# Layer 1 of a four-layer graph network: running row maxima, low parts of the probabilities on GpSimd, unit sums finished by VectorE and TensorE

**Profiler page.** The page is one execution under the profiler, slowest core; times in us unless marked ns, Lnnn a source line. Parts: engine busy times, 40 slices in busy tenths (PEclk is TensorE's granted clock), DMA queues, the critical chain, the costliest instruction groups (busy, mean ns, idle before and its releaser), DMA issues.

```text
span 264.4 us, 4986 instructions; the slowest of 8 cores (258.7 to 264.4 us)
## 1 busy us (share of the span) xinstructions
PE 209.8 (79%) x1701; PEld 140.5 (53%) x1723; DVE 199.7 (76%) x556; ACT 106.1 (40%) x161; POOL 119.9 (45%) x132
## 2 busy tenths in 40 slices
PE   6865989997886989879885896994696595978783
PEld 6442667663322344545543764552595492847672
DVE  3888965766787666999999646787989409849892
ACT  1453663420362233656452253303446421216541
POOL 5730321714152454668947363255858601028550
PEclk9999999999995556999999577999889859579999
DMA  5994000011121100000000000000000000000011
GB/s 130 298 307 123 0 2 2 0 27 48 49 51 47 26 0 2 0 2 2 1 2 0 2 0 2 0 1 2 0 0 0 4 0 1 0 0 2 0 43 40
DMA packets 8473, 8.08 MB, mean 31 GB/s; under 512 B 2048, under 2 KB 7424, under 8 KB 8448
## 3 DMA queue, kind: packets, MB, share of 16 engines
q1 hardware_dynamic: 8448, 7.75, 10.5%
HBM read 5.65 MB, written 0.52 MB: 23 GB/s over the span
## 4 chain that ended last, share of the span: by engine, by line
PE 40%; DVE 26%; issue 16%; POOL 11%; ACT 4%; DMA 1%; POOLq 1%; DVEq 0%; ACTq 0%
POOL adj_sb L1329 10%; DVE junk L1068 8%; DVE p_lo L1084 5%; PE bank L587 5%; PE bank L545 4%; PE bank L736 4%; PE bank L586 4%; PE bank L506 3%; PE bank L516 3%; PE bank L624 2%; PE bank L725 2%; DVE hn L939 2%; PE bank L570 1%; DVE stats L921 1%; PE bank L603 1%
## 5 line engine op out<-in xcount | busy, mean ns | idle before, releaser
L1281 POOL TENSOR_TENSOR p_lo<-p 128x704 f16<-128x704 f32 (+1 forms) x35 | 48.4, 1400 | 42.8 <-ACT p L823 42.6
L1068 DVE CUSTOM_DVE_ANT_0 junk<-bank,mask_a 128x512 bf16<-128x512 f32 x80 | 52.4, 683 | 15.9 <-PE bank L545 13.1
L823 ACT ACTIVATE p<-bank 128x1024 f32<-128x1024 f32 (+1 forms) x48 | 42.3, 882 | 49.0 <-PE bank L587 36.3
L725 PE MATMUL bank<-v,adj_sb 128*128 128x129 f32 x256 | 37.0, 297 | 10.9 <-ACT adj_sb L848 9.6
L1329 POOL TENSOR_TENSOR adj_sb<-adj_sb,mask_t 128x512 f32<-128x512 f32 x27 | 31.1, 1174 | 25.4 <-DVE adj_sb L1166 25.2
L725 PEld LDWEIGHTS bank<-v,adj_sb 128*128 128x128 f32 x256 | 33.3, 206 | 14.0 <-issue 8.3
L1084 DVE TENSOR_TENSOR p_lo<-p 128x320 f16<-128x320 f32 (+2 forms) x42 | 34.5, 826 | 3.7 <-ACT p L823 3.7
L848 ACT ACTIVATE adj_sb<-adj_sb,s_slope 128x512 f32<-128x512 f32 x32 | 22.8, 720 | 23.3 <-POOL adj_sb L1329 21.8
L587 PE MATMUL bank<-st_q,st_k 97*128 97x512 f16 x64 | 28.3, 443 | 4.1 <-issue 1.5
L1166 DVE SCALAR_TENSOR_TENSOR adj_sb<-adj_sb,s_rise,bank 128x512 f32<-128x512 f32 x32 | 22.7, 739 | 6.2 <-ACT adj_sb L866 6.1
L586 PE MATMUL bank<-mask_t,ident_b 128*128 128x512 bf16 x52 | 22.8, 438 | 3.4 <-issue 3.4
(11 more groups left out here) (149 smaller groups left out, 381.2 us busy)
## 6 DMA issues: line engine op xcount, KB each, us to landing
adj_sb<-in_adj SPq DMA_DIRECT2D x8, 512.0 KB, 10.6
x_sb<-in_x SPq DMA_DIRECT2D x2, 256.0 KB, 3.5
st_k<-high SPq DMA_DIRECT2D x16, 32.0 KB, 1.9
st_q<-high SPq DMA_DIRECT2D x16, 32.0 KB, 1.9
out<-x_sb SPq DMA_DIRECT2D x2, 256.0 KB, 2.3
w_v<-in_v SPq DMA_DIRECT2D x4, 64.0 KB, 7.1
st_k<-low SPq DMA_DIRECT2D x8, 32.0 KB, 1.9
st_q<-low SPq DMA_DIRECT2D x8, 32.0 KB, 1.8
```

Of the source, the lines that this page charges most:

```text
L725: last = pe.matmul(bank[:, bk, col:col + VW], p_gat[:, s % 4, tile_cols(n)], values[:, kt], start=first, stop=(kt == T - 1), skip_group_ch ...
L823: act.activation(p32[:, at, 0:width], flat, ACT.Exp, scale=scale).then_inc(exp_done, 1)
L1068: dve.tensor_tensor_reduce(junk[:, nth("S1", layer, u, t, kh) % WK], bk, mask_a[:, hf * HT + t, cols_of(kh)], 1.0, -3.0e38, ALU.add, ALU.m ...
L1281: pool.tensor_tensor(p_lo[:, at, cols], p32[:, at, cols], p_hi[:, at, cols], ALU.subtract)\
```

**Starting point.**

- time, median of 3: 264.7 us (263.3 to 266.29)
- profiled execution, its own time: 266.21 us
- its span on the slowest core: 264.4 us (cores 258.7 to 264.4)
- busy: PE, DVE, ACT, POOL: 209.8, 199.7, 106.1, 119.9 us
- chain that ended last, by engine: PE 40%, DVE 26%, issue 16%, POOL 11%, ACT 4%

**Reference program.**

```python
h = jnp.maximum(_layernorm(x, axis=-1), 0.0)
x = x + _L0_gnn_ref(h, adj, Ws, Wt, Wc)              # softmax over masked scores, one head of 64 features
h = jnp.maximum(_layernorm(x, axis=-1), 0.0)
# layer 1
Q, K, V = proj(Wq), proj(Wk), proj(Wv)               # 4 heads of 32
scores = jnp.einsum('bhnd,bhmd->bhnm', Q, K) / np.sqrt(HEAD_DIM)
scores = jnp.where(adj, scores, -jnp.inf)
attn = jax.nn.softmax(scores, axis=-1)
out = jnp.einsum('bhnm,bhmd->bhnd', attn, V).transpose(0, 2, 1, 3).reshape(b, n, 128)
x = x + out @ Wo.T + bo
# layers 2 and 3: graph attention with additive scores
```

**Patch.**

1. The reduction of the second key half starts from the first half's maximum and writes the unit's maximum as f16, scaled by 1/SHIFT; the MX items go. ScalarE negates and adds the bias when it copies the row.
2. In layer 1 GpSimd forms the whole low part (1024 columns) of steps 0 to 28, where it had 704 columns and VectorE 320. Steps 29 to 31 stay with VectorE.
3. At the end of a unit VectorE takes the reciprocal and scales both parts of the sums straight from PSUM; ScalarE's copy and GpSimd's add and multiply go. TensorE adds the two parts while it turns the rows, with 8 f32 matmuls by the identity where there were 4 transposes.
4. S1_RATE is 2.25 in place of 2.0; S1 items of a unit come by key half, and an M item no longer waits for the rate.

```diff
-S1_RATE = 2.0
+S1_RATE = 2.25
-DVE_COLS1 = 320
 ALL_DVE1 = 29
+AW = 2 * (DH + 1)
...
-        scores = [x for t in range(HT) for x in s1(1, u, t, 0, 1)]
-        waiting += scores[0:1] + [("M", 1, u - 1)] + scores[1:] + [("MX", 1, u)]
+        scores = [x for kh in range(2) for t in range(HT) for x in s1(1, u, t, kh)]
+        waiting += scores[0:1] + [("M", 1, u - 1)] + scores[1:]
...
-        while owed >= 1 and waiting:
+        while waiting and (owed >= 1 or waiting[0][0] == "M"):
...
-    if s >= ALL_DVE1:
-        return slice(0, 2 * HALF) if vector else None
-    return slice(0, DVE_COLS1) if vector else slice(DVE_COLS1, 2 * HALF)
+    return slice(0, 2 * HALF) if (s >= ALL_DVE1) == vector else None
...
-                    pe.wait_ge(acc1_out, u)
-                at, width = place(1, s, PLACES), 2 * DH + 1
+                    pe.wait_ge(o_ready, u)
+                at, width = place(1, s, PLACES), AW
...
-                    last = pe.transpose(bk[:, tile_cols(n)], o[:, n], ident_f[:])
+                    for part in range(2):
+                        last = pe.matmul(bk[:, tile_cols(n)], o[:, n, part], ident_f[:], start=(n == 0 and part == 0),
+                                         stop=(n == HT - 1 and part == 1), skip_group_check=True)
...
-                act.activation(dst[row, cols], bk[row], ACT.Copy).then_inc(m_row, 1)
-
-            def unit_sums(u):
-
-                act.wait_ge(av_done, nth("AV", 1, u * HT + HT - 1))
-                if u > 0:
-                    act.wait_ge(o_ready, u)
-                act.activation(acc1[:].rearrange("p t c -> p (t c)"), bank[:, ACC1_BANK, 0:HT * (2 * DH + 1)], ACT.Copy)\
-                    .then_inc(acc1_out, 1)
+                unit = SPLIT ** 2 * (1.0 if layer == 0 else float(np.sqrt(DH)))
+                act.activation(dst[row, cols], bk[row], ACT.Copy, scale=-1.0, bias=PBIAS * unit / SHIFT).then_inc(m_row, 1)
...
+                if kh == 0:
+                    least, dst = -3.0e38, mx_half[:, layer, u, t:t + 1]
+                else:
+                    dve.wait_ge(s1_done, nth("S1", layer, u, t, 0))
+                    least, dst = mx_half[:, layer, u, t:t + 1], mx[:, layer, u, t:t + 1]
                 dve.tensor_tensor_reduce(junk[:, nth("S1", layer, u, t, kh) % WK], bk, mask_a[:, hf * HT + t, cols_of(kh)],
-                                         1.0, -3.0e38, ALU.add, ALU.max, mx_half[:, u, kh, t:t + 1]).then_inc(s1_done, 1)
-
-            def negate_maxima(layer, u):
-
-                last_s1 = max(nth("S1", layer, u, t, kh) for t in range(HT) for kh in range(2))
-                unit = SPLIT ** 2 * (1.0 if layer == 0 else float(np.sqrt(DH)))
-                dve.wait_ge(s1_done, last_s1)
-                dve.tensor_tensor(mx[:, u], mx_half[:, u, 0], mx_half[:, u, 1], ALU.max).then_inc(mx_s, 1)
-                dve.wait_ge(mx_s, nth("MX", layer, u))
-                dve.tensor_scalar(mneg[:, u], mx[:, u], -1.0 / SHIFT, PBIAS * unit / SHIFT, ALU.mult, ALU.add)\
-                    .then_inc(mneg_ready, 1)
+                                         1.0 / SHIFT, least, ALU.add, ALU.max, dst).then_inc(s1_done, 1)
...
-            def unit_denominators(u):
-
-                if u > 0:
-                    dve.wait_ge(o_ready, u)
-                dve.wait_ge(acc1_out, u + 1)
-                dve.reciprocal(rec[:].unsqueeze(2), acc1[:, :, DH:DH + 1]).then_inc(rec1_s, 1)
+            def head_rows(u):
+
+                hf, h = divmod(u, HEADS)
+                sums = bank[:, ACC1_BANK, 0:HT * AW].rearrange("p (t s c) -> p t s c", t=HT, s=2)
+                dve.wait_ge(av_done, nth("AV", 1, u * HT + HT - 1))
+                dve.reciprocal(rec[:].unsqueeze(2), sums[:, :, 0, DH:DH + 1]).then_inc(rec1_s, 1)
+                if h == 0 and hf == 1:
+                    dve.wait_ge(ot_ready, nth("OT", 0))
+                dve.wait_ge(rec1_s, u + 1)
+                each = rec[:].unsqueeze(2).unsqueeze(3).to_broadcast([P, HT, 2, DH])
+                dve.tensor_tensor(o[:, :, :, h * DH:(h + 1) * DH], sums[:, :, :, 0:DH], each, ALU.mult).then_inc(o_ready, 1)
...
-            def head_rows(u):
-
-                hf, h = divmod(u, HEADS)
-                pool.wait_ge(rec1_s, u + 1)
-                if h == 0 and hf == 1:
-                    pool.wait_ge(ot_ready, nth("OT", 0))
-                pool.tensor_tensor(o_sum[:], acc1[:, :, 0:DH], acc1[:, :, DH + 1:], ALU.add).then_inc(osum_s, 1)
-                pool.wait_ge(osum_s, u + 1)
-                pool.tensor_tensor(o[:, :, h * DH:(h + 1) * DH], o_sum[:], rec[:].unsqueeze(2).to_broadcast([P, HT, DH]),
-                                   ALU.mult).then_inc(o_ready, 1)
```

More of the change, by code:

```diff
@@ L84, in make_schedule @@
     put(*s1(0, 0, 3, 0), ("TURN", 3), *s1(0, 0, 0, 1), *s1(0, 0, 1, 1), *s1(0, 0, 2, 1), ("V", 0, 0), *s1(0, 0, 3, 1))
-    put(("MX", 0, 0), ("QK", 0, 0, 1), ("QL", 0, 1, 0), ("M", 0, 0), ("QL", 0, 1, 1), ("VL", 0, 0), ("QL", 0, 0, 1))
+    put(("QK", 0, 0, 1), ("QL", 0, 1, 0), ("M", 0, 0), ("QL", 0, 1, 1), ("VL", 0, 0), ("QL", 0, 0, 1))
     put(("MASK", HT))
@@ L93, in make_schedule @@
         beside[2 * i] += s1(0, 1, i, 0, 1)
-        beside[2 * i] += [("MASK", HT + i + 1)] if i + 1 < HT else [("MX", 0, 1)]
+        beside[2 * i] += [("MASK", HT + i + 1)] if i + 1 < HT else []
         beside[2 * i + 1] += [("TURN", HT + i)]
@@ L119, in make_schedule @@
         put(*s1(1, 0, t, 1))
-    put(("QK", 1, 0, 1), *s1(1, 1, 2, 0), ("WARM", 6, 3), ("MX", 1, 0), ("QL", 1, 1, 1), ("M", 1, 0))
+    put(("QK", 1, 0, 1), *s1(1, 1, 2, 0), ("WARM", 6, 3), ("QL", 1, 1, 1), ("M", 1, 0))
     put(("VL", 1, 1), ("QL", 1, 0, 1))
-    waiting = s1(1, 1, 3, 0) + [x for t in range(HT) for x in s1(1, 1, t, 1)] + [("MX", 1, 1)]
+    waiting = s1(1, 1, 3, 0) + [x for t in range(HT) for x in s1(1, 1, t, 1)]
     for u in range(2, 2 * HEADS):
-        scores = [x for t in range(HT) for x in s1(1, u, t, 0, 1)]
-        waiting += scores[0:1] + [("M", 1, u - 1)] + scores[1:] + [("MX", 1, u)]
+        scores = [x for kh in range(2) for t in range(HT) for x in s1(1, u, t, kh)]
+        waiting += scores[0:1] + [("M", 1, u - 1)] + scores[1:]
     waiting += [("M", 1, 2 * HEADS - 1)]
@@ L305, in build @@
         st_k = [sb(f"st_k{h}", [S1_ROW1 + 1, N], F16) for h in range(HEADS)]
[L306 to L309, removed]
+        v1 = sb("v1", [P, HEADS, T, AW], F16)
+        o = sb("o", [P, HT, 2, D])
         o_t = sb("o_t", [P, HALF])
@@ L313, in build @@
         junk_g = sb("junk_g", [P, 2, HALF], BF16)
-        mx_half = sb("mx_half", [P, 2 * HEADS, 2, HT])
-        mx = sb("mx", [P, 2 * HEADS, HT])
-        mneg = sb("mneg", [P, 2 * HEADS, HT], F16)
+        mx_half = sb("mx_half", [P, 2, 2 * HEADS, HT])
+        mx = sb("mx", [P, 2, 2 * HEADS, HT], F16)
         p32 = sb("p32", [P, PLACES, 2 * HALF])
@@ L363, in build @@
         masked, turned_out = sem("masked"), sem("turned_out")
-        s1_done, mx_s, mneg_ready, m_row = sem("s1_done"), sem("mx_s"), sem("mneg_ready"), sem("m_row")
+        s1_done, m_row = sem("s1_done"), sem("m_row")
         s2_full, exp_done = sem("s2_full"), sem("exp_done")
@@ L367, in build @@
         rec_s, x_out = sem("rec_s"), sem("x_out")
-        acc1_out, rec1_s, osum_s, o_ready, ot_ready, bias_in, wo_out = (
-            sem("acc1_out"), sem("rec1_s"), sem("osum_s"), sem("o_ready"), sem("ot_ready"), sem("bias_in"), sem("wo_out"))
+        rec1_s, o_ready, ot_ready, bias_in, wo_out = (
+            sem("rec1_s"), sem("o_ready"), sem("ot_ready"), sem("bias_in"), sem("wo_out"))
         gate_s = sem("gate_s")
@@ L550, in maxima_row @@
                 row = S1_ROW0 if layer == 0 else S1_ROW1
-                pe.wait_ge(mneg_ready, nth("MX", layer, u))
+                pe.wait_ge(s1_done, max(nth("S1", layer, u, t, 1) for t in range(HT)))
                 for n in range(HT):
-                    last = pe.matmul(bk[row:row + 1, tile_cols(n)], mneg[:, u, n:n + 1], ident_h[:], start=(n == 0),
+                    last = pe.matmul(bk[row:row + 1, tile_cols(n)], mx[:, layer, u, n:n + 1], ident_h[:], start=(n == 0),
                                      stop=(n == HT - 1), skip_group_check=True)
@@ L893, in _ @@
                     place_maxima(*at)
-                elif kind == "OUT" and at[0] == 1:
-                    unit_sums(at[1])
                 elif kind == "EXP":
@@ L1038, in low_v @@
                 else:
-                    dve.tensor_tensor(v1[:, :, tiles, DH + 1:].rearrange("p h t d -> p t h d"),
+                    dve.tensor_tensor(v1[:, :, tiles, DH + 1:AW - 1].rearrange("p h t d -> p t h d"),
                                       bk.rearrange("p (t h d) -> p t h d", t=HT, h=HEADS),
@@ L1201, in _ @@
                     row_maxima(*at)
-                elif kind == "MX":
-                    negate_maxima(*at)
                 elif kind == "LO" and low_cols(*at, True):
@@ L1209, in _ @@
                     elif at[0] == 1:
-                        unit_denominators(at[1])
```

(4 more changed lines are left out.)

**Predicted.** VectorE was taken as the limit of layer 1's full-clock middle, with GpSimd setting the pace after the change. Terms +2 - 3.5 - 1.9 - 0.7 + 1.8 - 1.2 gave about -3.5 us; forecast 261.3 us, 256.5 to 266.5 in 8 of 10.

**Outcome.** The edit saved 4.8% of the run time.

The changed kernel takes 253.93 us (median, 251.25 to 255.67) against 265.5 us beside it: ratio 0.9516, 95% interval 0.9374 to 0.9658. Two of the four executions fell in the chip's slower state, and the ratio compares the fast ones alone. The forecast was 261.3 us, 256.5 to 266.5. The profiled executions have spans of 264.4 us before and 250.5 us after (slowest core; cores 245.9 to 250.5).

What follows compares the result with a forecast made beforehand.

Steps and rivals of the forecast that it cites:

- VectorE is the limit, and a step is about 2.05 us.: Layer 1's full-clock middle: VectorE, busy 9.86 of 10 us, is the limit; GpSimd's 1.48 us puts a step at 2.05 us.
- The middle gains nothing and loses about 2 us: Layer 1's full-clock middle: GpSimd's 1024 columns take 2.15 to 2.2 us, losing about 2 us over some 14 steps.
- 1.9 us of small operations go ahead of the first step.: Ahead of layer 1's first step: two small operations of the maxima, 0.60 and 1.29 us in the chain, go.
- The 0.7 us that was to go ahead of layer 0: Ahead of layer 0: small operations go likewise, saving about 0.7 us.
- 3 to 4 us come back where layer 2's first half stands between the steps: Layer 1's steps at 135 to 160 us, with layer 2's first half between: freed VectorE gives 3 to 4 us back.
- the rival: GpSimd paces all 29 steps, layer 2's normalisation waits, TensorE's clock halves again: 268 us; slower by over 1% had 0.21.
- The turning of the heads: At the end: 8 f32 matmuls where 4 transposes took 0.44 us, about 1.8 us more.
- The 1.2 us to be saved by a shorter way from the sums to the rows: At the end: the shorter way from the sums to the rows saves 1.2 us.

Runs made afterwards that it cites:

- low parts put back: The changed kernel with low parts split 704/320 between GpSimd and VectorE as before, everything else changed: 264.89 us, ratio 0.9997.
- maxima alone: Kernel before with second key half's reduction starting from first's maximum, MX items gone, S1 by key half, M items not held by rate: 265.53 us, ratio 1.0033.

**Why the prediction was wrong.**

The main cause of the 4.8% is that TensorE hardly stands still any more at the ends of layer 1's units, and that the half clock which followed the first of these waits is gone with it. A unit is one head and half of the queries, in four steps. Before, three of four full-clock steps took 1.75 us and the fourth 3.1 to 3.6, as TensorE waited for the next unit's row of maxima: ahead of the row's product for VectorE (1.62 us at the first unit's end, 0.17 us or none at later ones), and then 0.83 to 1.05 us while ScalarE copied the row. The change puts the row's product at least a step earlier, so that the copy runs beside other products, drops two small operations on the way to the maxima, and takes the low parts off VectorE, so that the maxima are there by then. The first five of eight units took 48.5 to 53.7 us before and take 39.6. With the running maxima and earlier rows alone the kernel took 265.5 us, with the low parts on GpSimd alone 267.3, and with both 254.5, against 264.1 to 264.8 for the kernel before. With the row's product put back into the last step, and all else changed, it took 259.2 us; units 3 to 5 then gained nothing, and half of the gain was left in units 1 and 2.

- **"VectorE is the limit, and a step is about 2.05 us." Here the forecast failed.** VectorE was busy 9.86 of 10 us, and the 2.05 was an average, from GpSimd's busy time and its time per step (6.94 of 10 us and 1.48 us give 2.13, and units 4 and 5 had 2.12 to 2.21). The average hid the pattern: 1.75 us, the pace at which TensorE's products follow each other, three times, then one long step. With the low parts on GpSimd alone VectorE's busy time fell to 6.86 of 10 us and the short steps stayed at 1.75, the long one at 3.1 or more. VectorE's work did lead up to the row, so the row moved alone gained nothing either; but the price of a unit's end, TensorE's wait behind the row, had no term ("issue" of 1.05 us at 117 us in the chain of before). A busy share near 1 on one engine was taken for the limit.

- **"The middle gains nothing and loses about 2 us" was wrong in sign.** Units 3 to 5 became 4.0 us shorter on the slowest core (27.7 to 23.7 us); some 2 us of that is half clock in unit 3, and on the two cores that had full clock there before they went from 25.4 to 23.8. One reason is the step just named, the other the price of GpSimd's low part: 2.15 to 2.2 us, scaled in proportion from a mean of 1480 ns for 704 columns. The 1024 columns took 1893 ns. The 1480 held contention with VectorE's own low parts: the instruction took 1352 ns at least and 1664 at most before, and 1892 to 1894 with VectorE's low parts gone. From 1359, its median, to 1892 is 533 ns for 320 columns; by that estimate about 0.19 us of the instruction does not grow with the columns, and proportion scaled it up too. Four steps of 1.893 are 7.57 us, and units take 7.6 to 8.1 us after: GpSimd is close to setting the pace now, as was feared, but at a pace faster than before.

- **The clock had no term in the sum.** The half clock of 10 to 24 us that every core showed from about 80 us on was taken as given. It followed the longest of these waits (1.62 and 0.83 us around 81 us) and is gone after the change on all cores. Ten idle products between and in these two waits, and nothing else (the 1.62 us stayed), took most of the half clock away, made units 1 and 2 of layer 1 5.7 us shorter on core 0 and the kernel 1.4% faster (261.9 us). So of the 10.1 us that units 1 and 2 gained there some 5.7 are the clock's. On six cores 3 to 7 us of half clock were left in that run, so it does not give the clock's whole price. The Trainium skill says on "TensorE: Matmul & The Clock Gate", Part 1, that the default state is throttled and that activity releases it; the trace agrees in that the half clock shrank to 0 to 7 us where ten products were added at the wait.

- **"1.9 us of small operations go ahead of the first step."** They went, but these two operations stood ahead of the second unit, not ahead of the first step: the first score product had started at 73.1 us, and they ran at 78.9 and 79.6. There they did count: TensorE's 1.62 us ended with the reduction behind them, which freed the row's bank at 81.44. The 0.7 us that was to go ahead of layer 0 can't be seen: layer 1's first score product starts at 73.1 to 75.5 us before and 73.0 to 76.0 after.

- **"3 to 4 us come back where layer 2's first half stands between the steps" was too much:** units 6 to 8 gained 1.2 us (31.8 to 30.6). VectorE's relief gave none of it: with the maxima and the low parts changed alone these units took 33.8 to 35.1 us, longer than the 31.7 to 33.0 of before, and the 30.5 to 31.6 came with the unit sums and the rate of 2.25. Layer 2's normalisation takes longer beside GpSimd's longer low parts, 5.8 us for four operations that took 4.1, which the rival named.

- **The turning of the heads** was put at 1.8 us more and cost 1.4 us more (1.83 against 0.44). The 1.2 us to be saved by a shorter way from the sums to the rows can't be seen: in both chains five products of layer 2 (2.06 us before, 2.34 after) stand on TensorE between the last sums and the turning.

- **The strongest rival, 268 us,** had GpSimd's pace and new half clock. GpSimd at its pace did not drop the clock: TensorE was busy 9.5 of 10 us at full clock. But the low parts alone, without the earlier row, did come out slower, 267.3 us.

What stays open: how much the unit sums on VectorE and the rate of 2.25 add. The whole change has a ratio of 0.9516 (0.9374 to 0.9658), the two parts without them 0.9617 (0.9579 to 0.9655); the intervals overlap. In the profiles layer 1's score products take 70.6 to 71.4 us against 73.8 to 75.0, so they seem to give some 3 us there, all of it in units 6 to 8, as the first five units take 39.6 us either way; but neither was run by itself. Nor was it run how much of the gain is the dropped operations of the maxima and how much the earlier row.

**What to carry to other kernels.**

Before taking a mean step from busy shares, list the single steps: one long step in four at a group's end can be a wait, and more throughput on the busiest engine did not touch it here (267.3 us). A small result that goes over several engines to the next group (here a row of maxima) should be put into the in-order queue early enough that its last copy runs beside other work, and its producer must be ahead by then; here either alone only moved the wait. An operation can also wait for the place that it writes to: look at what the instruction that ended a wait released. Where the clock is at half behind a wait, price the wait with the stretch that follows it.

**What the runs showed of the hardware.**

- GpSimd's and VectorE's element-by-element subtraction of two SBUF operands slow each other: VectorE's 320 columns took 479 to 490 ns wherever GpSimd was idle and up to 1675 ns beside it, and GpSimd's 704 columns 1352 to 1664 ns; with VectorE's low parts gone GpSimd's 1024 columns took 1892 to 1894 ns. The Trainium skill, "GPSIMD Engine Reference", section 1 (Specifications), says that GpSimd's SBUF interfaces are shared with VectorE and that instructions of VectorE with two SBUF inputs contend; the trace agrees. Reductions out of PSUM kept their 657 to 693 ns beside GpSimd.
- Small operations of VectorE suffer in proportion more: the maximum of two 128x4 tiles took 160 ns in free moments and 590 ns beside GpSimd's low parts, the scaling of 128x4 170 ns and 1290 ns.
- The half clock from about 80 us on, by the idle time of TensorE at the first unit's end:

```
                              idle ahead of row + ahead of scores, us   half clock from about 80 us on, us, by cores
before                              1.62 + 0.83                          10 to 24, all eight
low parts alone                     2.02 + 0.84                          10 to 21, all eight
low parts put back                  1.83 + none                          10 to 14, all eight
maxima alone                        1.83 + none                          10 to 17 on six, none on two
rows late again                     none + 0.84 to 0.99                  10 on two, none on six
ten products added                  1.62 + none to 0.33                  3 to 7 on six, none on two
maxima and low parts together       0.94 + none                          none
whole change                        0.94 + none                          none
```

The idle times agree on all eight cores (with ten products and with rows late in the range given), and the same wait was followed by half clock on some cores and by none on others, so the table orders the cases and is no rule.
